# Segment sums of a graph layer on one core: larger compare slots, paired marks, and gathered rows added by TensorE

**Trace summary.** How to read it: one execution, slowest core, us unless ns; L and a number is a source line. 1 busy time by engine, 2 the same in 40 slices (tenths; PEclk the granted TensorE clock), 3 DMA queues, 4 the chain that set the end, 5 groups by cost and what they waited for, 6 DMA issues and landing times.

```text
span 1503.3 us, 43214 instructions
## 1 busy us (share of the span) xinstructions
PE 1217.2 (81%) x15541; PEld 982.1 (65%) x15542; DVE 1346.7 (90%) x3537; ACT 840.8 (56%) x1767; POOL 1073.8 (71%) x1139
## 2 busy tenths in 40 slices
PE   1135777788887887888888888899999999999896
PEld 1134655556666776786655555688888888888753
DVE  4659999999998899899999999999999999999644
ACT  1044445668445656567454444577777677766454
POOL 9758777777777777777777777777777777777312
PEclk8555569999998999999999999999999999999997
DMA  2832444444444443434343443444443434433034
GB/s 103 212 85 79 118 107 121 114 112 114 114 111 114 109 111 106 116 101 118 109 114 106 107 118 101 114 110 113 113 113 105 114 108 113 113 102 92 22 79 93
DMA packets 159272, 162.50 MB, mean 108 GB/s; under 512 B 53817, under 2 KB 141801, under 8 KB 158729
## 3 DMA queue, kind: packets, MB, share of 16 engines
q1 hardware_dynamic: 124679, 122.86, 27.7%
q0 software_dynamic: 34384, 36.90, 12.0%
HBM read 154.78 MB, written 4.85 MB: 106 GB/s over the span
## 4 chain that ended last, share of the span: by engine, by line
DVE 37%; PE 34%; issue 16%; DVEq 5%; ACT 2%; POOL 1%; DMA 0%; POOLq 0%; ACTq 0%
DVE oh_key L878 13%; PE sums_ps L1092 12%; PE counted_ps L1076 12%; DVE oh_lo L874 7%; PE chunk_ps L1059 6%; DVE onehot L835 6%; DVE lists L856 3%; DVE gmsg L828 3%; DVEq L848 3%; PE turn_ps L1104 2%; DVE less_b L788 2%; ACT counts L674 1%; POOL xmsg L572 1%; DVEq L856 1%; PE counted_ps L1160 1%
## 5 line engine op out<-in xcount | busy, mean ns | idle before, releaser
L572 POOL DMA_INDIRECT xmsg<-in_x,idx_t x1025 | 992.5, 968 | 322.7 <-issue 308.8
L674 ACT CAST counts<-counted_ps 128x392 bf16<-128x392 f32 (+2 forms) x1375 | 675.2, 545 | 479.9 <-PE counted_ps L1076 469.6
L1076 PE MATMUL counted_ps<-oh_key,oh_lo 128*128 128x196 bf16 (+3 forms) x4206 | 525.8, 256 | 121.2 <-DVE oh_key L878 102.8
L878 DVE TENSOR_TENSOR oh_key<-counted_ps,tables 128x980 bf16<-128x980 f16 (+4 forms) x883 | 543.1, 615 | 0.0
L1092 PE MATMUL sums_ps<-x_parts,counts 128*128 128x193 bf16 (+4 forms) x4410 | 495.3, 249 | 0.1
L1076 PEld LDWEIGHTS counted_ps<-oh_key,oh_lo 128*128 128x128 bf16 x4206 | 291.3, 103 | 226.6 <-DVE oh_key L878 163.7
L1092 PEld LDWEIGHTS sums_ps<-x_parts,counts 128*128 128x128 bf16 (+4 forms) x4410 | 397.2, 109 | 37.8 <-issue 0.7
L874 DVE TENSOR_TENSOR oh_lo<-counted_ps,tables 128x640 bf16<-128x640 f16 (+3 forms) x883 | 413.6, 468 | 8.9
L1059 PE MATMUL chunk_ps<-onehot,cmsg 128*64 128x32 f32 (+1 forms) x4200 | 254.8, 232 | 26.2 <-DVE gmsg L828 23.8
L1059 PEld LDWEIGHTS chunk_ps<-onehot,cmsg 128*64 128x64 f32 x4200 | 220.8, 146 | 60.9 <-issue 42.2
L835 DVE TENSOR_TENSOR onehot<-counted_ps,rel_t 128x160 f32<-128x160 f32 (+1 forms) x625 | 235.9, 377 | 0.2
(11 more groups left out here) (96 smaller groups left out, 453.2 us busy)
## 6 DMA issues: line engine op xcount, KB each, us to landing
cmsg<-in_edge_attr SPq DMA_DIRECT2D x420, 160.0 KB
gmsg<-in_edge_attr SPq DMA_DIRECT2D x205, 160.0 KB
xmsg<-in_x,idx_t POOLq DMA_INDIRECT x1025
x_parts<-in_x SPq DMA_DIRECT2D x12, 256.0 KB, 3.3
out_nodes<-x_parts SPq DMA_DIRECT2D x12, 256.0 KB, 2.6
edge_records<-counts SPq DMA_DIRECT2D x1, 1575.0 KB
lists<-in_src SPq DMA_DIRECT2D x1, 1562.5 KB
lists<-in_dst SPq DMA_DIRECT2D x1, 1562.5 KB
```

The source lines that it names most:

```text
L572: pool.indirect_dma_start(xmsg[:, at * D:(at + 1) * D], None, x, bass.IndirectOffsetOnAxis(ap=idx_t[:, of:of + 1], axis=0)).then_inc(gathe ...
L674: nc.scalar.copy(to, ps.rearrange("p (n h) -> p h n", h=HI)).then_inc(unit_kept, 1)
L878: nc.vector.tensor_tensor(oh_key[s % RING][:, 0:n * w].rearrange("p (k n o) -> p k n o", k=n, o=2), key_ps[:, 0:w].rearrange("p (n o) -> p ...
L1076: mm = nc.tensor.matmul(unit_ps[u % BANKS][:, col:col + slot.key_cols], oh_lo[s % RING][:, n * P:(n + 1) * P], oh_key[s % RING][:, n * slo ...
```

**Timings so far.**

| | us |
|---|---|
| median of three runs | 1503.98 |
| the profiled execution, its own time | 1505.21 |
| its span | 1503.3 |
| VectorE (DVE) busy | 1346.7 (90%) |
| TensorE (PE) busy | 1217.2 (81%) |
| GpSimd (POOL) busy | 1073.8 (71%) |
| ScalarE (ACT) busy | 840.8 (56%) |
| first gather begins / last gather ends | 39.7 / 1407.1 |
| GpSimd's longest wait within the gathers, at 87 us | 10.8 |
| `src` landed / `dst` landed | 17.4 / 29.3 |

**Task.**

```python
msg = node_feat[src] + edge_feat                       # 400000 x 64
agg = jax.ops.segment_sum(msg, dst, num_segments=12500)
h = jax.nn.relu(agg @ W1 + b1)
x = _layernorm(x + (h @ W2 + b2), axis=-1)
```

**Modification.**

- 86 rows (430 chunks) are counted instead of 84, so 195 chunks are gathered instead of 205.
- A compare slot holds up to 12 passes of one node, 6 of two, 4 of three or 3 of four (before 10, 5, 3 and 2). The prices in `plan` and `timeline` change.
- Chunk jobs come in pairs of one kind; one VectorE instruction marks both, and one mixes both.
- The first third of the gathered chunks (64) is not mixed: TensorE multiplies the edge rows and the gathered rows one after the other into the same sum.
- The products of a block are spread between the pieces (units) of a slot, not behind the slot.
- The loads of `src` and `dst` and two stores to DRAM are each split in two, at a multiple of 16 rows. `xmsg` has 6 chunk slots instead of 5, `gmsg` 6 instead of 8.
- `turn_table` and `subtract` change their distances: the table is turned 5 slots ahead and `subtract` runs 6 slots ahead.

```diff
-CROWS = 84
+CROWS = 86
+SLOT = 12
...
-            cost = sum(t * (195 + 92 * w) for t in ts) / nodes
+            cost = sum(t * (85 + 86 * w) for t in ts) / nodes
...
-        while (at + n < len(passes) and (at + n) % P and passes[at + n][2] == width and n < 10
-               and (n + 1) * width * hi <= 10 * hi):
+        while (at + n < len(passes) and (at + n) % P and passes[at + n][2] == width and n < SLOT
+               and (n + 1) * width <= SLOT):
...
+def in_sixteens(rows):
+
+    return (0, rows // 16 * 16), (rows // 16 * 16, rows)
...
-    cost = [x.n * (195 + 92 * x.width) + 500 for x in slots]
+    cost = [x.n * (67 + 51 * x.width) + 290 for x in slots]
...
-    FIRST, LAST = 90.0, 36.0 + 6.6 * gathered + 1.4 * groups
+    FIRST, LAST = 90.0, 36.0 + 6.45 * gathered + 1.4 * groups
...
-    jobs = [(36.0 + chunk * (k + 1) + 5.0, "gather", k) for k in range(gathered)]
-    jobs += [(70.0 + (LAST - 70.0) * (i + .5) / counted, "count", i) for i in range(counted)]
+    pairs = [(36.0 + chunk * (k + 2) + 5.0, "gather", k) for k in range(0, gathered - 1, 2)]
+    pairs += [(70.0 + (LAST - 70.0) * (i + 1.) / counted, "count", i) for i in range(0, counted - 1, 2)]
...
+    BY_PE = GCH // 6 * 2
...
-    OSLOTS = 4
+    OSLOTS = 2
...
-    GSLOTS, XSLOTS, CSLOTS = 8, 5, 6
+    GSLOTS, XSLOTS, CSLOTS = 6, 6, 6
...
-            sp.dma_start(src_i, src_v).then_inc(src_in, 16)
-            sp.dma_start(dst_i, dst_v).then_inc(dst_in, 16)
+            for to, of, done in ((src_i, src_v, src_in), (dst_i, dst_v, dst_in)):
+                for a, b in in_sixteens(ROWS):
+                    sp.dma_start(to[a:b, :], of[a:b, :]).then_inc(done, 16)
...
                 if k >= XSLOTS and j == 0:
-                    pool.wait_ge(mixed, k - XSLOTS + 1)
+                    if k - XSLOTS < BY_PE:
+                        pool.wait_ge(summed, PLACE["gather", k - XSLOTS] + 1)
+                    else:
+                        pool.wait_ge(mixed, (k - XSLOTS - BY_PE) // 2 + 1)
...
+                to = gmsg[:, s * TILES * D:(s + n) * TILES * D]
+                nc.vector.tensor_tensor(to, to, xmsg[:, t * TILES * D:(t + n) * TILES * D], ALU.add).then_inc(mixed, 1)
...
             for s in range(NS + 1):
-                for place, kind, i in JOBS_AT[s]:
-                    mark(place, kind, i)
-                    if kind == "gather":
-                        mix(i)
-                    if place >= LAG:
-                        add(place - LAG)
+                for k in range(0, len(JOBS_AT[s]), 2):
+                    pair = JOBS_AT[s][k:k + 2]
+                    mark(pair)
+                    if pair[0][1] == "gather" and pair[0][2] >= BY_PE:
+                        mix(pair)
+                    for place, _, _ in pair:
+                        if place >= LAG:
+                            add(place - LAG)
...
+                pe.wait_ge(gin[s], 16 * (i // GSLOTS + 1))
+                pe.wait_ge(gathered[t], 16 * TILES * (i // XSLOTS + 1))
+                return [gmsg[:, s * TILES * D:(s + 1) * TILES * D], xmsg[:, t * TILES * D:(t + 1) * TILES * D]]
...
-                for j in range(TILES):
+                steps = [[(of, j) for of in parts for j in range(TILES)] for parts in rows]
+                for n in range(max(len(x) for x in steps)):
...
-                if s < NS:
-                    count_slot(s)
-                for b, h0, h1 in MULTIPLY.get(s, []):
-                    multiply(b, h0, h1)
+                parts = len(SLOTS[s].pieces) if s < NS else 1
+                for k in range(parts):
+                    if s < NS:
+                        count_piece(s, k)
+                    for b, h0, h1 in MULTIPLY.get(s, []):
+                        if h0 + (h1 - h0) * k // parts < h0 + (h1 - h0) * (k + 1) // parts:
+                            multiply(b, h0 + (h1 - h0) * k // parts, h0 + (h1 - h0) * (k + 1) // parts)
```

More of the change, by code:

```diff
@@ L128, in timeline @@
         gathers_at[s].append(divmod(g, 5))
-    jobs = [(36.0 + chunk * (k + 1) + 5.0, "gather", k) for k in range(gathered)]
-    jobs += [(70.0 + (LAST - 70.0) * (i + .5) / counted, "count", i) for i in range(counted)]
-    jobs.sort()
+    pairs = [(36.0 + chunk * (k + 2) + 5.0, "gather", k) for k in range(0, gathered - 1, 2)]
+    pairs += [(70.0 + (LAST - 70.0) * (i + 1.) / counted, "count", i) for i in range(0, counted - 1, 2)]
+    pairs.sort()
     jobs_at = [[] for _ in range(S + 1)]
     s = 0
-    for place, (_, kind, i) in enumerate(jobs):
-        t = jobs[min(place | 1, len(jobs) - 1)][0]
+    for q, (t, kind, i) in enumerate(pairs):
         while s < S and begin[s] < t:
             s += 1
-        jobs_at[s].append((place, kind, i))
+        jobs_at[s] += [(2 * q, kind, i), (2 * q + 1, kind, i + 1)]
+    kind, i = ("gather", gathered - 1) if gathered % 2 else ("count", counted - 1)
+    jobs_at[S].append((2 * len(pairs), kind, i))
     return gathers_at, jobs_at
@@ L157, in build @@
     GCH = NCH - CCH
+    assert NCH % 2 == 1
     COUNTED = CCH * CHUNK
@@ L164, in build @@
     NARROW_ROWS = narrow_chunks(N, E, CHUNK, SLIM, CCH) // TILES
-    width_of = lambda kind, i: SLIM if kind == "count" and i < NARROW_ROWS * TILES else WIN
+    width_of = lambda kind, i: SLIM if kind == "count" and (i | 1) < NARROW_ROWS * TILES else WIN
     HI = -(-N // P)
@@ L208, in build @@
     SEARCH = at_slots([(max(0, GROUP_FIRST[g] - 11), g) for g in later])
-    SUBTRACT = at_slots([(max(0, GROUP_FIRST[g] - 5), g) for g in later])
-    TURN_TABLE = at_slots([(max(0, GROUP_FIRST[g] - 6), g) for g in later])
+    SUBTRACT = at_slots([(max(0, GROUP_FIRST[g] - 6), g) for g in later])
+    TURN_TABLE = at_slots([(max(0, GROUP_FIRST[g] - 5), g) for g in later])
     MULTIPLY, TURN_SUMS, ADD_SUMS = {}, {}, {}
@@ L221, in build @@
         ADD_SUMS.setdefault(min(to + 3, NS), []).append(b)
+    BY_PE = GCH // 6 * 2
+    assert BY_PE % 2 == 0 and BY_PE <= GCH
     XC = PARTS * D + 1
     LAG = 2
-    OSLOTS = 4
+    OSLOTS = 2
     RING = 3
     TABLES = 3
-    GSLOTS, XSLOTS, CSLOTS = 8, 5, 6
+    GSLOTS, XSLOTS, CSLOTS = 6, 6, 6
     edge_v = edge_attr.rearrange("(c p j) f -> c p (j f)", p=P, j=TILES)
@@ L265, in build @@
         xmsg = sb("xmsg", [P, XSLOTS * TILES * D])
-        onehot = [sb(f"onehot{s}", [P, TILES * WIN]) for s in range(OSLOTS)]
-        oh_lo = [sb(f"oh_lo{k}", [P, 10 * P], bf16) for k in range(RING)]
-        oh_key = [sb(f"oh_key{k}", [P, 10 * HI], bf16) for k in range(RING)]
+        onehot = [sb(f"onehot{s}", [P, 2 * TILES * WIN]) for s in range(OSLOTS)]
+        oh_lo = [sb(f"oh_lo{k}", [P, SLOT * P], bf16) for k in range(RING)]
+        oh_key = [sb(f"oh_key{k}", [P, SLOT * HI], bf16) for k in range(RING)]
         tables = [sb(f"tables{k}", [P, 2 * P, 2], f16) for k in range(TABLES)]
@@ L309, in build @@
         list_i = [onehot[1][0:GROUPS, k * P // 2:(k + 1) * P // 2].bitcast(i16) for k in range(2)]
-        list_f = [onehot[2][0:GROUPS, k * P:(k + 1) * P] for k in range(2)]
+        list_f = [onehot[1][0:GROUPS, (k + 1) * P:(k + 2) * P] for k in range(2)]
         XH = HI // 2
@@ L464, in _ @@
             sp.wait_ge(most_made, 1)
-            sp.dma_start(most_dram.rearrange("(t k) -> t k", t=CROWS), most[0:CROWS, :]).then_inc(most_out, 16)
+            for a, b in in_sixteens(CROWS):
+                sp.dma_start(most_dram[a * FINES:b * FINES].rearrange("(t k) -> t k", k=FINES), most[a:b, :]).then_inc(most_out, 16)
             sp.wait_ge(records_made, 2)
-            sp.dma_start(record_dram[0:CFINE, :].rearrange("(t b) k -> t (b k)", t=CROWS),
-                         counts[0][0:CROWS, 0:FINES * REC].bitcast(i16)).then_inc(records_out, 16)
-            sp.wait_ge(most_out, 16)
+            for a, b in in_sixteens(CROWS):
+                sp.dma_start(record_dram[a * FINES:b * FINES, :].rearrange("(t b) k -> t (b k)", b=FINES),
+                             counts[0][a:b, 0:FINES * REC].bitcast(i16)).then_inc(records_out, 16)
+            sp.wait_ge(most_out, 32)
             for g in range(EARLY_GROUPS):
@@ L577, in load_records @@
                 pool.wait_ge(run_ready, g + 1)
-                pool.wait_ge(records_out, 32)
+                pool.wait_ge(records_out, 48)
                 if g >= 2:
@@ L625, in _ @@
         def _(act):
-            act.wait_ge(src_in, 16)
+            act.wait_ge(src_in, 32)
             nc.scalar.copy(src_f, src_i).then_inc(src_copied, 1)
@@ L665, in keep_unit @@
                     if unit.block == 0:
-                        act.wait_ge(records_out, 32)
+                        act.wait_ge(records_out, 48)
                     elif unit.block == 1:
@@ L750, in _ @@
             fine = lambda a: a.rearrange("t (b e) -> t b e", e=FINE)
-            dve.wait_ge(src_in, 16)
+            dve.wait_ge(src_in, 32)
             link(nc.vector.tensor_scalar(hi_i[0:CROWS, :], src_i[0:CROWS, :], LOG_P, None, ALU.arith_shift_right))
@@ L755, in _ @@
```

(58 more changed lines are left out.)

**Forecast.** The prediction took GpSimd's gathers to bound the kernel: 62 us saved by fewer gathers, 7 us by a shorter stall, 1 us added for a fetch, giving 1504 - 68 = 1436 us; 6 us for stalls made 1442 us, range 1424 to 1466.

**Effect.** Change in run time: +1.1%.

The changed kernel took 1521.84 us (median of ten runs, 1516.54 to 1525.27); the kernel before, in ten runs beside it, 1503.83 us. The ratio of the means is 1.0108, with a 95% interval of 1.0087 to 1.0128: 1.1% slower. The forecast was 1442 us. The profiled execution took 1519.91 us, its span is 1517.4 us.

The account below looks back on a forecast made before the run.

Parts of the forecast that it names:

- GpSimd paces the kernel: Long stage: GpSimd's row gathers, 1.25 to 1.27 us each with issue, fill the time up to the last gather at 1407 us.
- gains 62 us by 50 gathers: GpSimd in the long stage: ten chunks fewer, 50 gathers of 1.25 us, save 62 us.
- VectorE and TensorE would follow: Long stage: VectorE, about 165 us less work, and TensorE, sum unchanged, keep up with GpSimd in 62 us less time.
- 6 us allowed for stalls: TensorE's fullest part, where blocks are added: GpSimd stalls 6 us, taking the floor of 1436 to 1442 us.
- The other side: Late stage stretches by TensorE's unrepaid 65 us and 20 us of switching: 1504 - 68 + 85 = 1521 us; slower 0.03.
- The 20 us for switching between products: TensorE's late stage: changing between products adds 20 us, counted only in the slower case of 1521 us.
- VectorE's net saving of 165 us: VectorE: marks 45 us less, mixes 45 less, compares 105 less, 272 more nodes cost 30; net about 165 us less.
- the 146 ns: VectorE: fixed cost near 146 ns an instruction, from two forms of onehot; 312 fewer marks save 45 us.
- TensorE's sum unchanged: TensorE: unmixed rows 27 us, two blocks 21 and their passes 17 added; some 60 us lost with four-wide passes.
- The stall after the first chunks: GpSimd's 10.8 us stall early on mostly goes, through more DMA engines for lists and a sixth slot: 7 us.
- one more fetch of records: GpSimd: one record fetch is added, costing 1 us.
- two more blocks: TensorE: two blocks are added, costing 21 us, with 17 us for their passes, in its fullest part.
- the forecast's floor: GpSimd's time after its savings and the added fetch: 1504 - 68 = 1436 us.

**Why the prediction was wrong.**

The main cause of the outcome: VectorE makes the compares slot by slot, and between them it marks the edges of a pair of chunks and adds the sums of the pair before, which TensorE has made. With fewer and larger slots, such pairs fell into one slot or into neighbouring ones, and as the adds stand only one pair behind the marks, VectorE had to wait there until TensorE had used up all slots made, or all but one. VectorE's idle time ahead of the adds rose from 45.5 to 124.6 us; TensorE then waited for the next slot, and GpSimd for the addresses that VectorE makes. With the adds put one pair later and nothing else altered, the idle time is 27.2 us, and the time falls from 1521.8 to 1450.2 us.

What in the change made the short lag cost is shown in part. Two runs point to the slots (below). The spreading of the block products between the pieces of a slot, the fewer `gmsg` slots and the new distances of `turn_table` and `subtract` were in every run of the changed kernel, and no run took one of them back.

**That GpSimd paces the kernel, waits for nobody, and gains 62 us by 50 gathers.** Right for the work, wrong for the time. Its gathers, with the issue time between them, fell from 1301 to 1236 us. But it also waits, for the start addresses of the records that VectorE makes: 13.7 us before, 69.4 us after. These 56 us, with a start 7 us later and seven more fetches of records, undid the saving, and the last gather ended at 1406.8 us as against 1407.1. With the adds one pair later that wait is 2.5 us and the last gather ends at 1342.8 us.

**That VectorE and TensorE would follow, with 6 us allowed for stalls.** This is the step that failed. It compared sums of busy time with the time at hand: VectorE has less to do, TensorE no more, so both fit. Each sum did stay below the time at hand. What the sums can't show is the order between them. The forecast doesn't speak of the lag (`LAG = 2`, the same before and after), but a lag counted in jobs shrinks when counted in slots: two pairs following each other lay in the same or the next slot 24 times before and 111 times after. VectorE was busy 84% and TensorE 79% after the change, less than before, while both waited more. Keeping the short lag but letting no slot take a second pair gave 1473.1 us, 49 us back. Slots of 10 instead of 12 gave 1485.7 us. The longer lag in the kernel before gave 1499.7 instead of 1504.9 us. In place of the 6 us allowed for stalls stand the 72 us that the longer lag gives back.

**The other side, 1521 us by TensorE overfilled.** The number was met and the reason was not. Between 1000 and 1200 us, where it should have overflowed, TensorE was busy 184 of 200 us after, 195 before; and with all its work kept and only the adds one pair later, the kernel took 1450.2 us. With the 320 added products given back to VectorE as mixes it took 1521.9 us, the same. The 20 us for switching between products in that sum come from no row, and no run shows them. A number that agrees is no proof of its mechanism; this one agreed by luck.

**VectorE's net saving of 165 us.** It measured 72.5 us (1346.7 to 1274.2). The parts were right as rows: marks 44 us less (45 forecast), mixes 45 (45), both compares together 84 (75). But records of instructions that follow each other overlap: before the change a `mix` of 0.48 us begins at 1202.04 us and the next add at 1202.43. So what an instruction less gives back is not the 146 ns that two row lengths give but some 0.08 to 0.09 us less. The run with slots of 10 shows it: 216 instructions more, 13.1 us more busy time, 61 ns each. With 983 instructions fewer, that overlap, some 85 us, is most of the difference. The oversizing didn't decide the outcome, since VectorE still fitted.

**TensorE's sum unchanged.** Right: 1217.2 us before, 1202.6 after, though three blocks came, not the two forecast.

**The stall after the first chunks 7 us shorter, and one more fetch of records.** Wrong by 20 us in all, as sizes (6 us less forecast, 14 us more found). `src` landed at 10.7 us instead of 17.4, but GpSimd doesn't wait for it: it writes the lists of windows, and with 5104 windows instead of 4206 it began the gathers at 46.7 us instead of 39.7. The stall after the first chunks was 9.1 us instead of 10.8. And the records come in 40 fetches, seven more than before. One more fetch, and two more blocks, are what the plan gives at the old price: with that price alone restored the kernel made 34 fetches and 47 blocks, and took 1507.4 us, 14 less. The forecast took the narrower windows as a saving for VectorE's compares and left out the longer window lists and the fetches that their passes bring, 5104 passes against 4342. With these sizes the forecast's floor would have been 1504 - 62 + 9 + 7 - 2 = 1456 us, and the kernel with the longer lag took 1450.2.

**What to carry to other kernels.**

When work is packed into fewer, larger steps, look at every distance that the program counts in jobs or in steps (when a result is read, how many buffers lie between) and work out anew what it is in the other unit. A saving on each engine's sum is no saving of time where two engines hand work to each other both ways; look for the place where one waits with all buffers empty. And take the cost of one instruction from the distance between starts in the timeline, where nothing holds the next one back, and not from its row.

**What the runs showed of the hardware.**

- Row times of VectorE instructions overlap by some 0.08 to 0.09 us where nothing holds the next back (0.48 us long, next start after 0.39 us). What 216 instructions more cost was 61 ns each.
- The weight loads of the block products take longer with 125 columns than with 128. The rows after, weight loads alone:

```profile
L1117 PEld LDWEIGHTS sums_ps<-x_parts,counts 128*128 128x128 bf16 x2548 | 225.3, 98 | 2.2 <-issue 0.2
L1117 PEld LDWEIGHTS sums_ps<-x_parts,counts 128*125 128x125 bf16 x1960 | 194.1, 146 | 0.6
```

  Narrow windows come in units of five nodes, and 25 units make 125 rows. 20 blocks have that size after the change, 8 before. The Trainium skill, page "TensorE: Matmul & The Clock Gate", section "Weight-path perf modes — Fast Weight Load (FWL) and DoubleRow", says that the fast load needs exactly 128 weights and an input that is not fp32. The trace agrees: 98 ns for 128 bf16 columns, 146 ns for 125 of them (98 and 143 ns in the kernel before). No run shows what blocks of 128 would give in time.
- One-partition `iota` lists are dear for GpSimd: the `iota` group was busy 34.7 us before (4206 windows) and 41.6 us after (5104), ahead of the first gather, which shifts everything behind it.
- The shift of `src` on VectorE, one instruction on 3200 elements a partition, took 3.88 us before (84 partitions) and 10.35 us after (86). The two more partitions are not the reason: the same instruction with 86 of them took 1.8 us in the run with the old price and 1.9 us in the one that mixes all rows, and 9.8 to 10.4 us in the others. The cause stays open; the gathers didn't wait for it.
